# Layer norm of the next batch in the first steps of an attention batch instead of the later ones

## What was changed

For batches 1 and 2, while they are in the attention, the preparation of the next batch moves: the counts to steps 0 to 3, two in each, the root and its reciprocal to step 4, the normalizations to steps 6, 10, 14 and 18, and the turning and storing to blocks 0 to 3. Batch 0 keeps its places, and batch 3 has no successor. No operation is added or left out.

```diff
--- before.py
+++ after.py
@@ -1761,15 +1761,22 @@
 
 
         TWOS = M // 2
-        FIRST_QI = 3
-        COUNT_AT, ROOT_AT, INVERT_AT, NORM_AT = 9, 18, 18, 19
+        first_qi = lambda b: 3 if b == 0 else 0
+        root_at = lambda b: 18 if b == 0 else 4
+        norm_at = lambda b: 19 if b == 0 else 6
+
+        def counted_at(b, n):
+
+            if b == 0:
+                return range(n - 9, n - 8) if 0 <= n - 9 < M else ()
+            return range(2 * n, 2 * n + 2) if n < M // 2 else ()
 
         def turned_x(b, j):
-            return ps[:, j if b == 0 else 6 + (FIRST_QI + j) % 2, 256:512]
+            return ps[:, j if b == 0 else 6 + (first_qi(b - 1) + j) % 2, 256:512]
 
         def joins(b, qi):
 
-            return b + 1 < B and FIRST_QI <= qi < FIRST_QI + TWOS
+            return b + 1 < B and first_qi(b) <= qi < first_qi(b) + TWOS
 
         def x_place(part, b, j):
             tokens = part[:, b % 2 * N:b % 2 * N + N].rearrange("c (h w) -> c w h", w=W)
@@ -1903,7 +1910,7 @@
                         if qi >= 2:
                             pe.wait_ge(y_taken, b * QT + qi - 1)
                             if joins(b, qi - 2):
-                                pe.wait_ge(x_low, (b + 1) * TWOS + qi - 2 - FIRST_QI + 1)
+                                pe.wait_ge(x_low, (b + 1) * TWOS + qi - 2 - first_qi(b) + 1)
                         for kb in piece(qi, i):
                             for h in range(HEADS):
                                 n = qi * HEADS + h
@@ -1928,7 +1935,7 @@
                                 out(qi, i)
                             if i == 3:
                                 if joins(b, qi):
-                                    turn_x(b + 1, qi - FIRST_QI)
+                                    turn_x(b + 1, qi - first_qi(b))
                                 turn_inv(qi)
                     pe.wait_ge(y_taken, b * QT + QT)
                     for m in range(M):
@@ -2012,7 +2019,7 @@
                         dve.wait_ge(o_ready, b * QT + qi + 1)
                         dve.wait_ge(i_taken, b * QT + qi + 1)
                         if joins(b, qi):
-                            dve.wait_ge(x_high, (b + 1) * TWOS + qi - FIRST_QI + 1)
+                            dve.wait_ge(x_high, (b + 1) * TWOS + qi - first_qi(b) + 1)
                         v.tensor_tensor(y_rows[:, 4 * qi:4 * qi + 4], OUT[qi % 2].rearrange("c (h w) -> c h w", w=W),
                                         invT[:].rearrange("c (h w) -> c h w", w=W), ALU.mult).then_inc(y_taken, 1)
 
@@ -2027,15 +2034,15 @@
                             qi = (n - OUT_LAG - LATE) // 4
                             take_out(qi)
                             if joins(b, qi):
-                                low(b + 1, qi - FIRST_QI)
+                                low(b + 1, qi - first_qi(b))
                         if b + 1 < B:
-                            if 0 <= n - COUNT_AT < M:
-                                count(b + 1, n - COUNT_AT)
-                                if n > COUNT_AT:
-                                    aggregate(b + 1, n - COUNT_AT - 1)
-                            if n == COUNT_AT + M:
-                                aggregate(b + 1, M - 1)
-                            if n == INVERT_AT:
+                            for m in counted_at(b, n):
+                                count(b + 1, m)
+                                if m:
+                                    aggregate(b + 1, m - 1)
+                                if m == M - 1:
+                                    aggregate(b + 1, m)
+                            if n == root_at(b):
                                 invert(b + 1)
                     for half in range(2):
                         dve.wait_ge(z_ready, b * 2 + half + 1)
@@ -2108,12 +2115,12 @@
                             qi = (n - OUT_LAG - LATE_INV) // 4
                             take_inv(qi)
                             if joins(b, qi):
-                                high(b + 1, qi - FIRST_QI)
+                                high(b + 1, qi - first_qi(b))
                         if b + 1 < B:
-                            if n == ROOT_AT:
+                            if n == root_at(b):
                                 root_of(b + 1)
-                            if n >= NORM_AT and (n - NORM_AT) % 4 == 0 and (n - NORM_AT) // 4 < TWOS:
-                                normalize(b + 1, (n - NORM_AT) // 4)
+                            if n >= norm_at(b) and (n - norm_at(b)) % 4 == 0 and (n - norm_at(b)) // 4 < TWOS:
+                                normalize(b + 1, (n - norm_at(b)) // 4)
 
 
 def build(nc, a, out):
```

## The computation

```python
def _ln_t(v, eps=1e-05):
    m = jnp.mean(v, axis=-1, keepdims=True)
    s = jnp.var(v, axis=-1, keepdims=True)
    return (v - m) / jnp.sqrt(s + eps)

def _L3_attn_ref(x, W_attn, W_proj):
    B, T, C = x.shape
    hs = C // N_HEAD
    qkv = x @ W_attn
    q, k, v = jnp.split(qkv, 3, axis=2)
    ...
    att = jnp.einsum('bhqd,bhkd->bhqk', q, k) * scale
    att = jnp.where(causal, att, jnp.finfo(att.dtype).min)
    att = jax.nn.softmax(att, axis=-1)
    y = jnp.einsum('bhqk,bhkd->bhqd', att, v)
    y = y.transpose(0, 2, 1, 3).reshape(B, T, C)
    return y @ W_proj

t = t + _L3_attn_ref(_ln_t(t), L3_attn_W_attn, L3_attn_W_proj)
```

## Where the time went without the edit

| | us |
|---|---|
| median of 3 runs | 1152.87 (1149.69 to 1152.91) |
| profiled execution, own time | 1151.92 |
| its span | 1150.2 |
| PE busy in the span | 950.1 (83%) |
| DVE busy | 763.7 (66%) |
| ACT busy | 633.1 (55%) |
| POOL busy | 293.8 (26%) |

### Its profile

The page is one execution under the profiler, slowest core; times in us unless marked ns, Lnnn a source line. Parts: engine busy times, 40 slices in busy tenths (PEclk is TensorE's granted clock), DMA queues, the critical chain, the costliest instruction groups (busy, mean ns, idle before and its releaser), DMA issues. The chain is left out here.

```text
span 1150.2 us, 23006 instructions
## 1 busy us (share of the span) xinstructions
PE 950.1 (83%) x7914; PEld 781.8 (68%) x7916; DVE 763.7 (66%) x1931; ACT 633.1 (55%) x1439; POOL 293.8 (26%) x372
## 2 busy tenths in 40 slices
PE   4989999959086479999926798898989677999998
PEld 3968778847074379999914467575676455777785
DVE  6035566687826864444425887878778755989997
ACT  0034544434236016555516776868868566888885
POOL 1037300032300364444348988400000000000000
PEclk9989999979577559999967799999999888999999
DMA  7024200000000102222221111000000006455440
GB/s 284 5 64 145 80 0 0 1 0 1 0 1 18 56 15 64 62 62 62 58 81 37 50 31 31 11 1 1 1 1 2 1 9 143 96 113 111 92 82 18
DMA packets 34522, 54.29 MB, mean 47 GB/s; under 512 B 5090, under 2 KB 19826, under 8 KB 33800
## 3 DMA queue, kind: packets, MB, share of 16 engines
q1 hardware_dynamic: 30088, 44.28, 14.4%
q0 software_dynamic: 4352, 8.92, 3.1%
HBM read 44.14 MB, written 9.04 MB: 46 GB/s over the span
## 5 line engine op out<-in xcount | busy, mean ns | idle before, releaser
L1896 PE MATMUL psum<-ident,f_prob 128*128 128x128 f32 x576 | 94.5, 293 | 24.4 <-DVE f_probT L2001 10.5
L1995 DVE TENSOR_REDUCE f_neg_max<-psum 128x1 f32<-128x128 f32 (+7 forms) x128 | 94.8, 746 | 16.4 <-PE psum L1882 15.3
L2088 ACT ACTIVATE f_prob<-psum,f_neg_max 128x128 f32<-128x128 f32 (+7 forms) x128 | 95.2, 745 | 19.0 <-DVE f_neg_max L1995 17.6
L1580 ACT ACTIVATE e_hid<-psum,f_b 128x512 f32<-128x512 f32 x128 | 87.5, 690 | 29.9 <-PE psum L88 28.1
L1648 DVE TENSOR_TENSOR e_weighted<-e_hid,e_gate_all 128x512 f32<-128x512 f32 x128 | 87.4, 684 | 10.9 <-DMA e_gate_all<-gate_rows 10.9
L1392 DVE TENSOR_TENSOR e_hid<-e_gate,psum 128x342 f32<-128x342 f32 x72 | 36.8, 511 | 79.5 <-ACT e_gate L1352 76.8
L1265 POOL DMA_INDIRECT e_x_in<-x_rows,e_gather_from x72 | 68.1, 946 | 80.6 <-PE psum L1286 74.6
L1896 PEld LDWEIGHTS psum<-ident,f_prob 128*128 128x128 f32 x576 | 65.6, 148 | 32.7 <-issue 16.3
L1357 ACT COPY e_hidT<-psum 128x128 f32<-128x128 f32 (+1 forms) x216 | 42.7, 271 | 54.1 <-PE psum L1300 54.1
L1781 POOL DMA_INDIRECT f_y_in<-y_rows,pair_slot x64 | 63.1, 986 | 36.2 <-POOLq L1254 18.8
L1880 PE MATMUL psum<-f_k,f_q 128*128 128x512 f32 (+3 forms) x192 | 70.2, 424 | 1.1 <-ACT f_prob L2088 1.1
(11 more groups left out here) (374 smaller groups left out, 2658.9 us busy)
## 6 DMA issues: line engine op xcount, KB each, us to landing
e_gate_all<-gate_rows SPq DMA_DIRECT2D x16, 1024.0 KB, 11.4
y_rows<-e_y_out SPq DMA_DIRECT2D x72, 64.0 KB
conv_taps<-in_taps SPq DMA_DIRECT2D x8, 448.0 KB, 9.0
b_stage<-in_w SPq DMA_DIRECT2D x4, 684.0 KB, 4.6
conv_x<-in_x_conv SPq DMA_DIRECT2D x2, 1024.0 KB, 5.9
resid<-in_x_tok SPq DMA_DIRECT2D x1, 2048.0 KB, 14.3
x_rows<-y SPq DMA_DIRECT2D x1, 2048.0 KB, 8.7
y<-in_f SPq DMA_DIRECT2D x2, 1024.0 KB, 4.9
```

Source lines behind the costliest of these rows:

```text
L1580: s.activation(hid[n % HID][:], ps[:, n % 4], ACT.Gelu, bias=k.f1_b[:, n:n + 1]).then_inc(hid_taken, 1)
L1896: mm = t.transpose(TR[:, place(n, kb)], prob[n % 4][:, kb * P:kb * P + P], k.ident[:])
L1995: v.tensor_reduce(neg_max[:, n:n + 1], sc(n), AX.X, ALU.max, negate=True).then_inc(max_ready, 1)
L2088: s.activation(prob[n % 4][:, 0:(n // HEADS + 1) * P], sc(n), ACT.Exp, bias=neg_max[:, n:n + 1], accum_out=total[:, n:n + 1]).then_inc(pro ...
```

## Timing with the edit

The kernel now needs 0.53% more time.

The changed kernel took 1157.76 us (median of 6 runs, 1155.82 to 1159.75) against 1151.62 us for the kernel before in as many runs: a ratio of 1.0053, 95% interval 1.0037 to 1.0070. It is slower by half a per cent.

What follows compares the result with a forecast made beforehand. Early steps were taken to have no free engine (VectorE busy 16.80 of 18.1 us), late steps to be TensorE's (23.05 of 23.60). Terms summed to -0.3 us a batch, -0.6 over two: 1152.2 us, range 1148.0 to 1156.0.

Steps and rivals of the forecast that it cites:

- The preparation costs about 5.1 us of steps a batch: Exponentials of batches 1 and 2: about 5.1 us of each are preparation; only the place-dependent part can be won.
- The root between its table loads only moves: Root moved from step 18 to step 4: VectorE must stand for the same load and root, so counted 0.
- The counts cost 0.3 us more: Eight counts in the first four steps, where VectorE comes straight from the projections: an estimated 0.3 us more.
- Three normalizations, two high and two low halves: Entering the early steps, with ScalarE's 3.3 us of idle time absorbing about half: an estimated 1.5 us more.
- The late steps give back 1.1 us: Late steps, TensorE's: losing two pairs of transposes and that ScalarE work makes them an estimated 1.1 us less.
- The tail gives back 1.0 us: Tail, where VectorE waits 1.91 us for the last high half: an estimated 1.0 us less.
- The strongest way to end slower: Early steps: root's stall and ScalarE's extra work lengthen the chain, clock below 0.91; 2.5 us a batch, about 1158 us.

## Review

### Why the prediction was wrong

The forecast was no change, 1152.2 us in a range of 1148.0 to 1156.0; it became 1157.76, slower by 0.53% (0.37% to 0.70%).

The main cause: the normalizing, turning and storing of the next batch cost much more among the first steps of a batch than among the last. With only these three put back to the late steps, and the counts and the root left early, the kernel took 1152.72 us, a ratio to before of 1.0013 (0.9999 to 1.0027), and with all of it early 1157.76, a ratio of 1.0053. Each against the kernel before in its own series (1150.91 and 1151.62), the loss shrank from 6.1 to 1.8 us.

Point by point, for batch 2:

- The preparation costs about 5.1 us of steps a batch. Right: 46.36 us of steps before (first to last exponential of batch 2; 46.52 in batch 1), against 41.46 in the last batch, which prepares nothing.
- The root between its table loads only moves, 0 us. It became a little cheaper: leaving out the loads saved 2.84 us of batch 2 with the root at step 18 and 2.10 with it at step 4, in batch 1 2.89 and 1.05 (normalizing, turning and storing late in all of them). The forecast had not seen how the late price comes about: 1.79 us of stall, and then 1.05 us in the next twelve steps, where TensorE's mean granted clock was 0.93 with the loads and 1.00 without. The Trainium skill, ScalarE: Activation LUTs, section "What ACT_TABLE_LOAD costs", has about 1283 ns for a load; the trace agrees, with 1.28 us for each.
- The counts cost 0.3 us more. Too small: steps 0 to 4 grew by 1.08 us and the counts' leaving shortened steps 10 to 16 by 0.74 (7.21 to 6.47 with only the counts and the root moved), but steps 4 to 10 grew as well. With the table loads left out, moving the counts and the bare root cost 1.14 us of batch 2 with its gap to the next (69.96 against 68.82) and 2.64 of batch 1 (71.60 against 68.96). With the loads it was 0.40 (72.10 against 71.70) and 0.85 (72.69 against 71.84). So that the two together came near the forecast 0.3 us in batch 2 is luck: one term was too small, and the other, put at nothing, was a gain.
- Three normalizations, two high and two low halves cost 1.5 us among the early steps, since idle time of ScalarE absorbs half. This is the step that failed. Steps 5 to 18, which hold just this work, took 17.56 us with it early and 14.07 with it late: 3.5 us (2.9 in batch 1). With step 18 and its fourth normalization it is 19.37 against 15.68: 3.7 us (3.1 in batch 1). In steps 10 to 16, at the full clock, two normalizations and two high halves added 2.06 us of ScalarE's time (5.83 to 7.89) and the stretch grew by 2.28 (6.47 to 8.75): nothing was absorbed. With only the normalizations given to GpSimd, ScalarE's busy time there fell by 1.37 us and the stretch by as much (8.75 to 7.38).
- The late steps give back 1.1 us for it. Near in size, wrong in reason: they gave back 1.34 (25.12 to 23.78), but 0.87 of it came with the counts and the root moved alone (24.25), at a clock of 1.00 instead of 0.93. Moving the preparation itself won only 0.47.
- The tail gives back 1.0 us. Right: from the last exponential to the first of the next batch it is 25.34 before and 24.41 after, 0.93.

So in batch 2 the early place of normalizing, turning and storing costs 3.7 us and wins 0.47 in the late steps and 0.95 in the tail, a loss of 2.28 us; counts and root add 0.40. In batch 1 the two losses are 1.75 and 0.85. Together that is the measured loss of 2.68 us in batch 2 and 2.60 in batch 1.

Why was idle time no slack? The order of the operations and the waits suggest it. ScalarE's idle time in an early step lies between its copy of the turned exponentials and the next exponential, which needs VectorE's largest of new scores, which need TensorE, which needs an older exponential. The timeline of ScalarE after the change shows such a place, steps 10 to 12 of batch 2:

```profile
798.23 0.58 ACT L2095 ACTIVATE f_prob<-psum,f_neg_max 128x384 f32<-128x384 f32 x1 [1.52 <-DVE f_neg_max L2002]
798.71 0.19 ACT L2095 ACTIVATION_READ_ACCUMULATOR f_prob<-psum,f_neg_max 128x1 f32 x1
798.80 0.86 ACT L2065 ACTIVATE f_normal<-resid,f_shift,f_scale 128x128 f32<-128x128 f32 x2
799.57 0.46 ACT L2101 COPY f_probT<-psum 128x384 f32<-128x384 f32 x1
799.93 0.58 ACT L2095 ACTIVATE f_prob<-psum,f_neg_max 128x384 f32<-128x384 f32 x1
800.41 0.20 ACT L2095 ACTIVATION_READ_ACCUMULATOR f_prob<-psum,f_neg_max 128x1 f32 x1
800.50 0.26 ACT L2107 COPY f_invT<-psum 128x128 f32<-128x128 f32 x1
800.64 0.62 ACT L2070 CAST f_xT_hi<-psum 128x256 fp32r<-128x256 f32 x1
801.04 0.70 ACT L2095 ACTIVATE f_prob<-psum,f_neg_max 128x512 f32<-128x512 f32 x1
```

The normalization (0.86) and the high half (0.62) stand straight ahead of a copy and an exponential that follow without idle time: they lengthen the step. The 1.52 us of waiting at the top belong to another step, behind the turning of a pair. The timeline of TensorE at that point shows it, at 1.2 GHz:

```profile
795.66 0.66 PE L1918 MATMUL psum<-f_probT,f_val 128*32 128x128 f32 x8
796.25 0.69 PE L1849 MATMUL psum<-ident,f_normal 128*128 128x128 f32 x2
796.73 0.42 PE L1925 MATMUL psum<-ident,f_inv_wide 128*128 128x128 f32 x1
796.80 0.67 PE L1887 MATMUL psum<-f_k,f_q 128*128 128x384 f32 x1
```

Two turned blocks take 0.69 us there and delay the scores on which VectorE and then ScalarE wait. With the late place the wait for the same exponential was 0.77 us; there the scores also ran at the higher clock (0.42 us instead of 0.67), so that not all of the difference is the turning.

What TensorE waited for says the same. In steps 10 to 16 of batch 2 it stood three times for an exponential, 1.47 us together (0.36, 0.62, 0.49); with normalizing, turning and storing late its trace shows no wait there. In neither of the two does a wait of TensorE for a stored pair show in steps 5 to 19, so the PSUM bank that the turned pair shares with the output is not what cost.

```profile
800.66 0.55 PE L1903 MATMUL psum<-ident,f_prob 128*128 128x128 f32 x3 [0.36 <-ACT f_prob L2095]
...
803.72 0.66 PE L1903 MATMUL psum<-ident,f_prob 128*128 128x128 f32 x4 [0.62 <-ACT f_prob L2095]
...
806.59 0.56 PE L1887 MATMUL psum<-f_k,f_q 128*128 128x512 f32 x2 [0.49 <-ACT f_prob L2095]
```

Of the 3.7 us, the normalizations on ScalarE are 1.70: with them on GpSimd steps 5 to 19 of batch 2 took 17.67 us. The other 2.0 are the turning, the storing and their waits, which were not separated.

The strongest way to end slower had been put at 2.5 us a batch, about 1158 us: exponential, turn and copy lengthening each other, and a clock below 0.91. The size came out (2.6 us a batch) and so did the coupling; the clock of steps 0 to 18 of batch 2 fell from 0.90 to 0.79, and steps 5 to 10 ran at 0.51. The part that it gave to the root's stall did not: with the table loads left out the early place still cost 2.62 us of batch 2 (2.28 with them) and 1.26 of batch 1 (1.75).

### What to carry to other kernels

Idle time of an engine inside a tight chain of three engines need not be slack; in steps 10 to 16 here none of it was. Before side work is moved there, ask which step of the chain stands behind it in the same engine's list, and price it in full. The place for side work is where one engine is saturated and the others truly wait for it, here ScalarE behind TensorE in the wide steps, where the same preparation cost 0.47 us of twelve steps and 0.95 of the tail. A comparison with a stretch that does no such work (here the last batch) gives the price of the late place before anything is changed; it should be read by stretch, not only in sum.

### What the runs showed of the hardware

A stall can cost again after it has ended. Behind the root at step 18 of the kernel before, twelve steps of batch 2 took 25.12 us at a mean granted clock of 0.93 and, without the loads, 24.07 at 1.00 (batch 1: 25.15 at 0.93, 24.06 at 1.00). TensorE had stood for 1.90 us; it resumed at 1.2 GHz and was back at 2.4 by 807.20 us. The loads, the resumption and the windows there:

```profile
800.13 1.28 ACT L2051 ACT_TABLE_LOAD   x1
...
801.91 1.28 ACT L2088 ACT_TABLE_LOAD   x1
...
803.42 1.30 PE L1896 MATMUL psum<-ident,f_prob 128*128 128x128 f32 x5 [1.90 <-DVE f_probT L2001]
...
804.20:805.20 1.00, 1.00 (x11) 0.32 (x9) 0.84 (x2) 1.00 (x5) 0.00 (x0) 0.50 0.00 0
...
807.20:808.20 1.00, 1.00 (x14) 0.65 (x9) 0.94 (x4) 1.00 (x2) 0.00 (x0) 1.00 0.00 0
```

The early steps of a batch do not always get the same clock: in batch 3, with the same instructions, steps 5 to 10 took 4.33 us (clock 0.84) in the kernel before, 4.87 (0.65) in the changed one, and 3.93 (1.00) with the counts and the root early and the rest late. What decides it was not tried; it makes single readings of these steps uncertain by about half a microsecond. Of the 3.7 us above, 0.93 lie in steps 5 to 10; the account rests on steps 10 to 16 and on whole batches.
